# Raw feed-forward weights move by GpSimd's queue, and the plan of slots is made from other lengths

**Trace summary.** One profiled execution on the slowest core, in us unless ns is written; L12 is line 12 of the kernel. 1 busy time (PEld: TensorE's weight loads), 2 busy tenths in 40 slices (PEclk: granted clock), 3 DMA queues, 4 the chain that ended last, 5 costly groups with the idle time before them and its releaser, 6 DMA issues.

```text
span 786.2 us, 27914 instructions; the slowest of 8 cores (770.1 to 786.2 us)
## 1 busy us (share of the span) xinstructions
PE 657.3 (84%) x11746; PEld 414.8 (53%) x11746; DVE 479.9 (61%) x1050; ACT 388.4 (49%) x759; POOL 169.5 (22%) x322
## 2 busy tenths in 40 slices
PE   3788999788897878886979995997889689899588
PEld 2335465444554555554757764854346236665385
DVE  3488876389875767884466144222964599893411
ACT  4128647223676656654674662213283117779410
POOL 5013413122241222132121212042222100011200
PEclk9999999899998888999999997999699759999789
DMA  4574542352776666546765244723442305321171
GB/s 122 117 183 124 109 124 61 90 117 59 221 212 181 168 188 172 160 132 182 218 186 161 83 119 93 225 65 76 101 125 65 90 3 161 100 73 51 46 217 52
DMA packets 78181, 98.94 MB, mean 126 GB/s; under 512 B 13199, under 2 KB 57552, under 8 KB 77802
## 3 DMA queue, kind: packets, MB, share of 16 engines
q1 hardware_dynamic: 77098, 96.96, 44.9%
q0 software_dynamic: 960, 0.20, 0.2%
HBM read 68.88 MB, written 24.50 MB: 119 GB/s over the span
## 4 chain that ended last, share of the span: by engine, by line
PE 55%; DVE 16%; DMA 9%; issue 8%; SPq 7%; ACT 4%; POOL 1%; DVEq 0%; ACTq 0%; POOLq 0%
PE pd L1343 20%; PE po L1492 12%; PE pr L1343 11%; PE pf L1343 5%; DVE mxC L1292 5%; DVE mxS L1292 4%; SPq L827 3%; DMA room<-parts 3%; PE pd L1423 2%; PE pf L1423 2%; ACT ET L1159 2%; DMA KS<-scr_k 2%; SPq L845 2%; DMA QS<-MT 1%; DMA X<-x_dram 1%
## 5 line engine op out<-in xcount | busy, mean ns | idle before, releaser
L1159 ACT ACTIVATE ET<-pr 128x512 f32<-128x512 f32 (+1 forms) x510 | 274.1, 598 | 130.2 <-PE pr L1343 128.0
L1292 DVE TENSOR_REDUCE mxC<-pd 128x1 f32<-128x384 f32 (+1 forms) x372 | 192.0, 564 | 71.3 <-PE pd L1343 70.4
L1343 PE MATMUL pd<-KS,QS 96*32 96x384 bf16 (+2 forms) x1844 | 158.2, 382 | 53.3 <-issue 25.2
L1343 PE MATMUL pr<-QS,KS 128*32 128x256 bf16 (+1 forms) x4020 | 174.0, 283 | 14.1 <-ACT ET L1159 9.6
L1492 PE MATMUL po<-ET,V 128*32 128x256 f32 (+3 forms) x2040 | 172.2, 395 | 2.4 <-ACT OU L1171 0.8
L1343 PEld LDWEIGHTS pr<-QS,KS 128*32 128x32 bf16 (+1 forms) x4020 | 118.6, 99 | 72.4 <-ACT ET L1159 13.3
L1343 PEld LDWEIGHTS pd<-KS,QS 96*32 96x32 bf16 x1844 | 57.3, 101 | 99.4 <-issue 42.8
L1492 PEld LDWEIGHTS po<-ET,V 128*32 128x32 f32 (+3 forms) x2040 | 62.7, 112 | 41.0 <-ACT ET L1159 10.7
L999 POOL TENSOR_TENSOR room<-raw,room 128x384 fp32r<-128x384 f32 x40 | 40.1, 1004 | 121.3 <-ACT room L1079 121.2
L1343 PE MATMUL pf<-KS,QS 96*32 96x384 bf16 (+2 forms) x556 | 61.0, 385 | 3.9 <-DVE mxC L1292 2.1
L1292 DVE TENSOR_REDUCE mxC<-pf 128x1 f32<-128x384 f32 (+1 forms) x108 | 60.8, 563 | 5.4 <-PE pf L1343 4.3
(11 more groups left out here) (124 smaller groups left out, 797.6 us busy)
## 6 DMA issues: line engine op xcount, KB each, us to landing
room<-parts SPq DMA_DIRECT2D x60, 320.0 KB, 4.1
parts<-room SPq DMA_DIRECT2D x40, 256.0 KB, 2.7
raw<-ff_w_dram SPq DMA_DIRECT2D x40, 192.0 KB, 4.0
KS<-scr_k SPq DMA_DIRECT2D x45, 144.0 KB, 2.9
KS<-scr_k SPq DMA_DIRECT2D x65, 96.0 KB, 2.7
scr_k<-split SPq DMA_DIRECT2D x30, 144.0 KB, 2.6
ff_room<-ff_w_dram SPq DMA_DIRECT2D x2, 1600.0 KB, 9.2
scr_q<-split SPq DMA_DIRECT2D x30, 96.0 KB, 2.3
```

What stands on the lines that cost most here:

```text
L1159: activation(ET[0:q.rows[k], s % 2, e, :], pr[job % PR][0:q.rows[k], :], ACT.Exp).then_inc(score_free, 1)
L1292: v.reduce_max(mx[q.kind][:, t, h, c:c + 1], banks[UNIT_BANK[no]][:, 0:last - first], AX_X).then_inc(unit_free, 1)
L1343: ins = mm(to[own, :], weights[:, own], moving, start=start, stop=stop)
```

**Starting point.**

| what | value |
|---|---|
| time, median of 3 runs | 786.67 us (784.77 to 788.38) |
| time of the profiled execution | 788.05 us |
| its span on the slowest core | 786.2 us (cores: 770.1 to 786.2) |
| busy: PE, PEld, DVE, ACT, POOL | 84%, 53%, 61%, 49%, 22% |
| chain that ended last | PE 55%, DVE 16%, DMA 9%, issue 8%, SPq 7%, ACT 4%, POOL 1% |
| mean granted TensorE clock of this core | 0.922 |
| DMA issues of the 40 "w" places | 40 loads of 192 KB, 40 stores of 256 KB, 40 of 64 KB |
| when the "w" places run | 190.8 to 445.8 us |

**Computes.**

```python
# one layer; it is applied twice with different weights
h1 = _ln(x, n1_g, n1_b)
x = _attn(h1, h1, q1, k1, v1, o1_w, o1_b, heads) + x
h2 = _ln(x, n2_g, n2_b)
x = _attn(h2, context, q2, k2, v2, o2_w, o2_b, heads) + x
h3 = _ln(x, n3_g, n3_b)
proj = h3 @ ff_w1 + ff_b1          # 320 -> 2560
a, g = jnp.split(proj, 2, axis=-1)
return a * jax.nn.gelu(g, approximate=False) @ ff_w2 + ff_b2 + x
```

**Modification.** The load of a raw tile and the two stores of its parts are issued by GpSimd instead of SyncE. On GpSimd the load of tile n+2 and then the stores of tile n come right behind the subtraction of tile n, in the same place of the plan; on SyncE the stores and then the load came one slot later. The first two loads stand at the same steps as before. Besides, some twenty lengths of the plan's model are changed, and with them two limits (`AFTER["k2b"]`, `HOLD["k2c"]`), so that `make_plan` puts places, units and steps into other slots. What is computed, the tiles and the instructions of each place are the same.

```diff
--- before.py
+++ after.py
@@ -198,25 +198,25 @@
 
 
 
-PE_LENGTH = {"t1": 0.965, "t2": 0.406, "t3": 0.35, "tc": 0.0, "q1": 1.6, "k1": 2.29, "q2": 2.29, "v1": 0.664, "o1": 1.201, "o2": 1.52,
-             "d1": 0.45, "d2": 0.371, "k2": 0.679, "v2a": 1.0, "v2b": 1.76, "g": 0.95, "a": 0.378, "ff2": 1.16}
-ACT_LENGTH = {"t1": 0.74, "t2": 0.283, "t3": 1.07, "tc": 0.55, "q1": 0.67, "k1": 0.47, "q2": 2.29, "k2": 0.221, "v1": 1.378,
-              "v2a": 0.97, "v2b": 1.2, "g": 0.155, "gelu": 10.88, "w": 0.557}
-DVE_LENGTH = {"d1": 2.1, "d2": 3.36, "o1": 0.776, "o2": 0.72, "ff2": 0.24, "a": 3.407, "n1": 0.681, "n2": 1.596, "n3": 2.06, "q1": 0.14, "k1": 0.392,
+PE_LENGTH = {"t1": 1.518, "t2": 0.491, "t3": 0.402, "tc": 0.0, "q1": 1.167, "k1": 2.29, "q2": 2.29, "v1": 0.664, "o1": 1.201, "o2": 1.52,
+             "d1": 0.573, "d2": 0.245, "k2": 0.679, "v2a": 1.0, "v2b": 1.76, "g": 0.95, "a": 0.378, "ff2": 1.16}
+ACT_LENGTH = {"t1": 0.776, "t2": 0.283, "t3": 1.204, "tc": 0.55, "q1": 0.67, "k1": 0.737, "q2": 2.039, "k2": 0.221, "v1": 1.378,
+              "v2a": 0.97, "v2b": 1.2, "g": 0.155, "gelu": 10.88, "w": 0.38}
+DVE_LENGTH = {"d1": 2.1, "d2": 2.777, "o1": 0.602, "o2": 0.72, "ff2": 0.24, "a": 3.578, "n1": 0.793, "n2": 1.596, "n3": 2.06, "q1": 0.115, "k1": 0.365,
               "q2": 0.175, "k2": 0.464}
 
-BEHIND = {"d1": 0.568, "d2": 0.4, "q1": 4.4, "k1": 2.552, "q2": 5.681, "k2": 1.9, "n1": 2.38, "n2": 3.21, "n3": 3.01}
-SCORES, WEIGH, UNIT, REDUCE, EXPONENTIALS = 0.305, 0.229, 0.0, 0.49, 0.94
+BEHIND = {"d1": 0.568, "d2": 0.14, "q1": 4.793, "k1": 2.552, "q2": 5.681, "k2": 1.9, "n1": 2.38, "n2": 3.21, "n3": 1.893}
+SCORES, WEIGH, UNIT, REDUCE, EXPONENTIALS = 0.305, 0.229, 0.0, 0.413, 0.94
 STAGED, MAXIMA, MOVED, DIVIDED = 4.5, 4.73, 2.1, 7.452
 LOADED_AT = {"x": 2.331, "ctx": 25.05}
 SHORT = ("t1", "t2", "t3", "tc")
 OPEN_LENGTH, MOST_UNITS = 1.6, 3
 LATER, LEAD = 4, 0.115
 
-AFTER = {"k2a": 11, "k2b": 53, "k2c": 57, "v2a": 22, "v2b": 40}
-
-
-HOLD = {"k2a": 12, "k2b": 40, "k2c": 60, "v2a": 28, "v2b": 60}
+AFTER = {"k2a": 11, "k2b": 52, "k2c": 57, "v2a": 22, "v2b": 40}
+
+
+HOLD = {"k2a": 12, "k2b": 40, "k2c": 59, "v2a": 28, "v2b": 60}
 
 
 def family(place):
@@ -768,21 +768,6 @@
             def load_bias(n, l):
                 sp.dma_start(brow[:, n, :], w["biases"][l:l + 1, n, :].partition_broadcast(P)).then_inc(bias_in[n], 16)
 
-            def load_raw(n):
-                l, c = divmod(n, 2 * FM)
-
-                if n >= 2:
-                    sp.wait_ge(raw_low, n - 1)
-                sp.dma_start(raw[:, n % 2, :], w["ff_w1"][l, c]).then_inc(raw_in[n % 2], 16)
-
-            def store_parts(n):
-                l, c = divmod(n, 2 * FM)
-                sp.wait_ge(raw_low, n + 1)
-                to, tiles = parts[l][c], w_split[:, n % 2, :, :].bitcast(F32)
-                sp.dma_start(to[:, 0:4, :].rearrange("p (s k) n -> p s k n", s=2),
-                             tiles[:, :, 0:2 * P].rearrange("p s (k n) -> p s k n", k=2)).then_inc(parts_out[n % 2], 16)
-                sp.dma_start(to[:, 4, :].rearrange("(s p) n -> p s n", s=2), tiles[0:64, :, 2 * P:]).then_inc(parts_out[n % 2], 16)
-
             def load_chunk(cc):
                 (s, i, f) = list(CHUNK_NO)[cc]
                 l = layer(s, i)
@@ -848,8 +833,6 @@
             def load_now(what, k, l):
                 if what == "bias":
                     load_bias(k, l)
-                if what == "raw":
-                    load_raw(k)
                 if what == "turned":
                     load_turned(k, l)
                 if what == "weights":
@@ -864,11 +847,6 @@
                 s, i, f = place[:3]
                 if s in SPLIT_STAGES:
                     store_split(place[:3])
-                if s == "w":
-                    n = W_SPLIT[place[:3]]
-                    store_parts(n)
-                    if n + 2 < len(W_SPLIT):
-                        load_raw(n + 2)
                 if s in STAGE and FILL[place[:3]] + 1 == RELOAD["v2"]:
                     sp.wait_ge(fill_ready, RELOAD["v2"])
                     load_weights("v2", 1)
@@ -966,6 +944,21 @@
                 gp.memset(V[kind][:, tiles * VROW:], 1.0).then_inc(consts, 1)
             set_ones(2 * JP, 2 * JP + 2 * T)
 
+            def load_raw(n):
+                l, c = divmod(n, 2 * FM)
+
+                if n >= 2:
+                    pool.wait_ge(raw_low, n - 1)
+                gp.dma_start(raw[:, n % 2, :], w["ff_w1"][l, c]).then_inc(raw_in[n % 2], 16)
+
+            def store_parts(n):
+                l, c = divmod(n, 2 * FM)
+                pool.wait_ge(raw_low, n + 1)
+                to, tiles = parts[l][c], w_split[:, n % 2, :, :].bitcast(F32)
+                gp.dma_start(to[:, 0:4, :].rearrange("p (s k) n -> p s k n", s=2),
+                             tiles[:, :, 0:2 * P].rearrange("p s (k n) -> p s k n", k=2)).then_inc(parts_out[n % 2], 16)
+                gp.dma_start(to[:, 4, :].rearrange("(s p) n -> p s n", s=2), tiles[0:64, :, 2 * P:]).then_inc(parts_out[n % 2], 16)
+
             def root_and_bias(stage, i, t):
                 no, l = LN0[stage, i], layer(stage, i)
                 at = HT * no + t
@@ -998,6 +991,9 @@
                     pool.wait_ge(raw_high, n + 1)
                     gp.tensor_tensor(w_split[:, n % 2, 1, :], raw[:, n % 2, :], w_split[:, n % 2, 0, :].bitcast(F32),
                                      ALU.subtract).then_inc(raw_low, 1)
+                    if n + 2 < len(W_SPLIT):
+                        load_raw(n + 2)
+                    store_parts(n)
                 if s == "k2":
                     j, ((r, m), _, cols) = SPLIT[place[:3]], split_job(place)
                     tiles = split[0:m, j % SPLIT_RING]
@@ -1043,6 +1039,8 @@
             for slot in PLAN:
                 if slot.step in range(4, 8):
                     set_ones(*LATER_ONES[slot.step - 1])
+                if slot.step in LOADS and LOADS[slot.step][0] == "raw":
+                    load_raw(LOADS[slot.step][1])
                 for q in slot.puts:
                     put_maxima(q)
                 for n, u in slot.units:
```

**Estimate beforehand.** From about 190 to 446 us it took TensorE as 80 to 90% busy, the rest of the chain short waits, some for keys. Sum: 787 - 5 (queue) + 1 (GpSimd) - 2 (lengths) = 781 us, range 766 to 796.

**Effect.** Run time went down by 2.5%.

The kernel after takes 766.0 us (median of 4 runs, 764.05 to 768.0); the kernel before took 785.72 us beside it. The ratio is 0.975 with a 95% interval of 0.970 to 0.980: 19.7 us faster. Some executions, whatever the kernel, run at a lower granted clock on some of their cores and some per cent longer; times and ratios in this document leave them out, and for the kernel after with its raw tiles turned back the profiled execution is such a one, so its stretches are not read.

A forecast was written before the change was run, and what follows sets the result against it.

The forecast's parts named there:

- The queue of SyncE: First cross attentions: three issues per raw tile and the waits behind them leave SyncE; little on the chain, about 5 us gained.
- 10.8 us of key transfers in its stretch: Between 225 and 262 us the chain holds KS transfers of 4.26 and 6.51 us; bytes stay, so most of it stays.
- 3 to 4 us in one part and as much again in the rest: Gain at 225 to 262 us: 1 us issue, perhaps 2 to 3 us queueing; as much in the other first cross attentions.
- the share of SyncE's own issues in the chain (3.6%): Between 225 and 262 us SyncE's own issues make 3.6% of the chain, DMA of keys 29.1%.
- both the issues and the waits for GpSimd's subtraction: SyncE, about 190 to 446 us: 1.7 us of issues for each of 40 places, about 66 us, and 42.1 us of waits go.
- The new lengths: Whole span: work moves between slots, which no row prices; mean gain 2 us, spread 8 either way.
- GpSimd's issues: 120 more issues at 0.59 us, 71 us in a 255 us window busy about a quarter; later splits and maxima cost perhaps 1 us.
- The rival: GpSimd's short-row stores take say 2 us each, 240 us in that window; splits run late, about 796 us; slower overall: 0.27.

**Why the prediction was right in its direction and short in its size.**

The forecast was 781 us, with 766 to 796 as range; it came out at 766.0, a gain of 19.7 us where 6 were forecast. The direction was foreseen; that the time still lies in the range, on its very lower end, is luck: the wide spread holds it and not the sum. The main cause of the outcome is that TensorE no longer stops for the keys of each new group in the first cross attentions. Between the sums of the first and of the sixth cross group ("the stretch") it stopped before, ahead of the scores of a group, 3.6 times a core for over 2.5 us, 13.4 us in all, and after not once; its mean granted clock rose from 0.907 to 0.973, and the time fell from 127.7 to 111.8 us, 15.9 of the 20.0 us by which the last group's sums come earlier. Two parts of the change do this: the raw tiles' transfers no longer stand in SyncE's queue (7.7 us of the stretch by itself), and the raw tiles stand one step later against the key loads (4.9 and 6.2 us).

**The queue of SyncE: mechanism right, size wrong.** The forecast named the key loads that stood behind the raw tiles' issues and waits in SyncE's queue, and priced them at about 5 us, as most of the 10.8 us of key transfers in its stretch was to stay and little of the queue's work lay on the chain. With the queue move alone the kernel took 777.4 us for 786.8, a gain of 9.4. The step that failed is that sum. Its own terms, 3 to 4 us in one part and as much again in the rest, make 6 to 8 us and not 5; and it took the share of SyncE's own issues in the chain (3.6%) for what its queue costs. But a queue that is late shows up as TensorE's stop. The first key load of three groups (the fourth and fifth cross group of the first pass and the first of the second, C0.3, C0.4 and C1.0) was issued 6.4, 5.1 and 5.4 us after ScalarE began the step at which the plan puts it, and 0.4, 0.9 and 2.3 us with the queue moved. All values of the table are means of 8 cores of one execution; the stops are those over 2.5 us ahead of score matmuls "pd", and REDUCE is the plan's length of one maximum.

| kernel | first key load issued behind its step, C0.3, C0.4, C1.0, us | stops, us a core | mean granted clock | stretch, us |
|---|---|---|---|---|
| before | 6.4, 5.1, 5.4 | 13.4 | 0.907 | 127.7 |
| queue move alone | 0.4, 0.9, 2.3 | 6.3 | 0.941 | 120.0 |
| queue move, raw tiles one step later | 1.8, 0.3, 2.7 | 2.2 | 0.948 | 115.2 |
| queue move, REDUCE 0.413 | 0.7, 0.9, 3.4 | 1.7 | 0.962 | 118.0 |
| queue move, REDUCE 0.413, raw tiles one step later | 1.3, 0.6, 1.1 | 0.4 | 0.970 | 111.8 |
| new lengths alone | 6.0, 1.7, 7.0 | 5.0 | 0.952 | 119.2 |
| stores and next raw load two slots later on SyncE | 6.2, 0.0, 6.3 | 7.5 | 0.947 | 120.7 |
| after | 1.3, 0.7, 1.4 | 0.0 | 0.973 | 111.8 |
| after, with empty issues on SyncE | 4.1, 1.2, 3.6 | 4.9 | 0.954 | 115.3 |

Every kernel with a shorter stretch than before has shorter stops and a higher clock. A late load is not the whole of it: in two kernels two of the three loads were as late as before, and the stretch was still 7 to 8 us shorter.

**What one stop costs.** The forecast counted transfers, not what follows a stop. On its slowest core the kernel before stood still 3.1 to 5.1 us four times in 245 to 345 us, and behind the longest it ran 5.5 us at a clock of 0.56. Two windows of 40 us from 240 us on, first of the kernel before, then of after (the first busy time is TensorE's, with the matmuls started; the clock is the third number from the end):

```profile
240.00:280.00 40.00, 32.29 (x676) 21.13 (x676) 27.11 (x55) 28.46 (x53) 9.67 (x17) 0.83 0.61 175
280.00:320.00 40.00, 33.33 (x693) 22.73 (x697) 28.79 (x62) 23.51 (x48) 9.91 (x15) 0.83 0.57 164
```

```profile
240.00:280.00 40.00, 35.98 (x850) 23.61 (x853) 32.09 (x70) 33.69 (x64) 27.46 (x44) 0.96 0.67 206
280.00:320.00 40.00, 34.04 (x826) 23.22 (x820) 34.85 (x73) 29.07 (x58) 27.01 (x44) 1.00 0.64 192
```

TensorE is busy 33 us of 40 before and 35 after, but starts 676 and 693 matmuls before against 850 and 826: the busy share hid the clock.

**What in the queue mattered.** The forecast counted both the issues and the waits for GpSimd's subtraction, and both seem to count. Three small stores put back on SyncE for each raw tile gave back 3.4 us by ratio (0.9794 for 0.9751, with overlapping intervals) and 3.5 us of the stretch. With the stores and the next raw load two slots later, and all issues left on SyncE, its waits for the subtraction fell from 24.6 to 13.4 us and the kernel gained 0.9%; that edit changes the order against the key loads too.

**The new lengths: taken for 2 us with a spread of 8, measured 7.9.** With the new lengths alone the kernel took 778.9 us for 786.8; on top of the moved queue they bring 10.7 us by ratio (0.9887 to 0.9751). That no row prices them was true of the times, but not of the plan: what changes in it for the raw tiles is one turn. They go to every third slot, and one slot fewer lies ahead, so they stand one step of the attention later against the key loads. The turn alone moved three kernels by 0.6 to 0.8%, and took 4.9 and 6.2 us out of the stretch. With the queue (7.7 us), REDUCE (2.0, at the size of the chips' own differences) and the turn (6.2), the whole 15.9 us of the stretch are accounted for. Of some twenty changed lengths, what acts in the stretch is thus mainly the number of slots that lie ahead. The rest of their gain lies outside it: the kernel with the queue, REDUCE and the turn took 0.982 of before, after takes 0.975.

**GpSimd's issues: price right, harmless.** The forecast had 71 us for the 120 issues that GpSimd takes over; the three of a tile take 0.59, 0.72 and 0.62 us, 77 us in all, and GpSimd's busy time rose by 78. The rival, that a store with hundreds of short rows would take 2 us and hold the splits up, did not come about:

```profile
L952 POOL DMA_DIRECT2D raw<-ff_w_dram x40: 569/592/632, 105.4 to 415.9; - x40
L958 POOL DMA_DIRECT2D parts<-room x40: 717/717/783, 192.5 to 427.5; - x40
L960 POOL DMA_DIRECT2D parts<-room x40: 617/622/627, 193.3 to 428.3; - x40
```

(duration in ns, least, median and most). The Trainium skill, "SBUF — State Buffer", section "SBUF: two separate sides", warns that VectorE, while it runs an operation in a 2-port mode, keeps GpSimd from writing the descriptors of a DMA. No such delay of an issue shows here: VectorE was busy 32 and 35 of 40 us in the two windows above and the longest issue took 0.78 us. Whether any of its operations was of that kind, no run here shows. The raw loads land in 4.0 us in the median on either queue. The Trainium skill, "Perfetto Trace Analysis", section "DMA Optimizations", says that where the making of descriptors is the bottleneck, balancing DMAs over the engines that can issue them may help; the runs agree so far as that moving three issues of each raw tile from SyncE to GpSimd alone took the kernel to 0.989, and SyncE's waits for free key room rose from 3.4 us before to 57.0 after.

**What stays open.** Why the turn of the raw tiles helps isn't shown. Key loads start no sooner with it (the table) and land no sooner (3.5 us in the median with the queue alone and 3.5 with the turn added), yet TensorE's whole idle time in the stretch falls from 17.3 to 14.0 us, and from 17.8 to 14.0 in the pair with REDUCE. About half of the gain lies between the second and the third cross group (24.0 us, 21.4 with the turn), where ScalarE has the copies of turned weights beside the raw tiles; that they collide there is only argued. How the 12.1 us that the queue gains under the new plan divide between waits and bytes is open past the 3.4 us that small stores gave back. About 4 us of the whole gain lie outside the stretch; 3.0 of them fall between the sums of the first cross group of the second pass and those of the first self attention group of the third (340.2 to 564.7 us before), and weren't followed.

**What to carry to other kernels.**

In a kernel that runs by a fixed plan, ask of each issuing queue whether it is ahead of the plan or behind it: here the loads of keys hardly ever had to wait for their room (3.4 us) where TensorE stopped for them, and waited 57.0 us where it didn't. It is a sign and not a measure, as the new lengths alone took 8 us out of the stretch with 5.5 us of such waits. Read a stop of TensorE with the granted clock behind it: here the slow matmuls after a stop of 5.06 us cost about half as much again. Where work is placed by a count of slots, change that turn by itself before trusting a new set of lengths: here it was worth 0.6 to 0.8%, about half of the 1.4% that the new lengths brought beside the moved queue.

**What was not expected of the hardware.**

GpSimd's issue of a store of 128 rows with 4 pieces of 512 bytes took 0.717 us, not several times its smallest one (0.59 us); on SyncE the same store takes 0.41 us to issue, in the median. And a DMA issue on SyncE whose data are 8 KB costs 0.435 us in the median, no less than the 0.41 us of that store of 256 KB: three of them for each of 40 tiles went with a kernel about 3.4 us longer.
